# Attention in float32 parts: every third unit weighs its values in two products of TensorE, and GpSimd sums the column that is left over

## What was changed

In every third key tile of a round (tile number divisible by 3, and all 512 queries in use; 172 units of 576) the two weighings by `ph` become one product of 128 columns of `va`: the 65 high ones and the first 63 low ones. The sums of the low part then land in rows 65 to 127 of `ps_y`. The 64th low column does not fit: GpSimd multiplies `ph` by it (a 128x512 tensor_scalar) and adds the result to a running sum (a 128x512 tensor_tensor), and one product per round with `to_last` adds the column sum to row 63. `ph` gets a fourth buffer, and ScalarE waits for GpSimd before it writes one again. At a round's end ScalarE copies all 128 rows, TensorE turns 128 rows, ScalarE copies the 64 sums of the high part to `total`, and VectorE adds the 63 low ones, and multiplies, one unit later than before. GpSimd's diagonals are now placed between its sums.

```diff
+    ONE_PASS_OF = 3
...
+    one_pass = [lo == 0 and kt % ONE_PASS_OF == 0 for _, kt, lo in second]
...
+    diagonals_at = {max(0, begin[n] - MAXIMA_AHEAD + 1) if n != 2 else begin[n] - SPREAD_AHEAD - 1: n for n in range(2, R)}
...
-        ph = [m.sb(f"sa_ph{b}", [P, CH], F32R) for b in range(3)]
+        ph = [m.sb(f"sa_ph{b}", [P, CH], F32R) for b in range(4)]
+        acc = m.sb("sa_acc", [P, CH])
+        part = [m.sb(f"sa_part{b}", [P, CH]) for b in range(2)]
+        tail = [m.sb(f"sa_tail{b}", [P, CH], F32R) for b in range(2)]
+        to_last = m.sb("sa_to_last", [P, DA], F32R)
+        total = m.sb("sa_total", [P, TPC, D])
...
+            def add_last(t):
+                n, kt, _ = second[t]
+                low = va[ROUNDS[n][0]][:, kt, 2 * DA - 2:2 * DA - 1].bitcast(F32)
+                weights, i = ph[t % 4][:].bitcast(F32), passes_to[t] - 1
+                is_first, is_last = t == begin[n], not any(one_pass[t + 1:begin[n + 1]])
+                to = tail[n % 2] if is_last else acc
+                if is_first and n >= 2:
+                    pool.wait_ge(p_used, begin[n - 1])
+                if i > 0:
+                    pool.wait_ge(scaled, i)
+                    pool.wait_ge(added, adds_to[t - 1])
+                pool.wait_ge(ph_done, t + 1)
+                pool.tensor_scalar(to[:] if is_first else part[i % 2][:], weights, low, 1.0, ALU.mult, ALU.mult).then_inc(scaled, 1)
+                if not is_first:
+                    pool.wait_ge(scaled, i + 1)
+                    pool.tensor_tensor(to[:], part[i % 2][:], acc[:], ALU.add).then_inc(added, 1)
...
-            for n in range(R):
+            for n in range(2):
                 diagonals(n)
+            for t in range(T):
+                if one_pass[t]:
+                    add_last(t)
+                if t in diagonals_at:
+                    diagonals(diagonals_at[t])
...
+                if one_pass[t]:
+                    pe.matmul(ps_y[:, lo:CH], va[g][:, kt, 0:P], ph[t % 4][:, lo:CH], start=t == begin[n], stop=False, skip_group_check=True)
+                    return
...
             def weigh_low(t):
+                if t + 1 == begin[n + 1]:
+                    pe.wait_ge(scaled, passes_to[t])
+                    pe.wait_ge(added, adds_to[t])
+                    pe.matmul(ps_y[0:DA, :], to_last[:], tail[n % 2][:], start=False, stop=False, skip_group_check=True)
...
-                    last = pe.transpose(ps_x[:, it * DA:(it + 1) * DA], ysb[:, it * P:(it + 1) * P], ident[0:DA, 0:DA])
+                    last = pe.transpose(ps_x[:, it * P:(it + 1) * P], ysb[:, it * P:(it + 1) * P], ident[:])
...
-                act.activation(ysb[:], ps_y[0:DA, :], ACT.Copy).then_inc(y_kept, 1)
+                act.activation(ysb[:], ps_y[:], ACT.Copy).then_inc(y_kept, 1)
+            def keep_total(n):
+                act.wait_ge(y_turned, n + 1)
+                if n > 0:
+                    act.wait_ge(y_done, n)
+                act.activation(total[:], ps_x[:].rearrange("p (t d) -> p t d", d=P)[:, :, 0:D], ACT.Copy).then_inc(total_kept, 1)
...
+                if t >= 4:
+                    act.wait_ge(scaled, passes_to[t - 4])
-                act.activation(ph[t % 3][:, lo:CH], ps_s[t % 3][:, lo:CH], ACT.Copy).then_inc(ph_done, 1)
+                act.activation(ph[t % 4][:, lo:CH], ps_s[t % 3][:, lo:CH], ACT.Copy).then_inc(ph_done, 1)
+                if n > 0 and t == begin[n] + 2:
+                    keep_total(n - 1)
...
             def finish(n):
-                dve.wait_ge(y_turned, n + 1)
+                dve.wait_ge(total_kept, n + 1)
...
+                dve.tensor_tensor(total[:, :, 0:D - 1], total[:, :, 0:D - 1], px[:, :, DA:P], ALU.add).then_inc(total_done, 1)
...
-                dve.tensor_tensor(yo[n % 2][:], px[:, :, 0:D], spread(rec[:], 2, D), ALU.mult).then_inc(y_done, 1)
+                dve.tensor_tensor(yo[n % 2][:], total[:], spread(rec[:], 2, D), ALU.mult).then_inc(y_done, 1)
...
-                if n > 0 and t == begin[n] + 2:
+                if n > 0 and t == begin[n] + 3:
                     finish(n - 1)
```

More of the change, by code:

```diff
@@ L955, in sequence_attention @@
     closes = {begin[n + 1] - 1: n for n in range(R)}
+    one_pass = [lo == 0 and kt % ONE_PASS_OF == 0 for _, kt, lo in second]
+    passes_to = [sum(one_pass[:t + 1]) for t in range(T)]
+    adds_to = [sum(one_pass[s] and s not in begin for s in range(t + 1)) for t in range(T)]
+    diagonals_at = {max(0, begin[n] - MAXIMA_AHEAD + 1) if n != 2 else begin[n] - SPREAD_AHEAD - 1: n for n in range(2, R)}
+    assert len(diagonals_at) == R - 2
     with ExitStack() as ctx:
@@ L970, in sequence_attention @@
         dg = [m.sb(f"sa_dg{b}", [P, TPC, P], F32R) for b in range(2)]
-        ph = [m.sb(f"sa_ph{b}", [P, CH], F32R) for b in range(3)]
+        ph = [m.sb(f"sa_ph{b}", [P, CH], F32R) for b in range(4)]
         pl = [m.sb(f"sa_pl{b}", [P, CH], F32R) for b in range(3)]
-        ysb = m.sb("sa_ysb", [DA, CH])
+        acc = m.sb("sa_acc", [P, CH])
[3 more added lines that the diff above has]
+        total = m.sb("sa_total", [P, TPC, D])
+        ysb = m.sb("sa_ysb", [P, CH])
         rec = m.sb("sa_rec", [P, TPC])
@@ L997, in sequence_attention @@
         p_used = m.sem("sa_p_used")
+        scaled = m.sem("sa_scaled")
+        added = m.sem("sa_added")
+        last_set = m.sem("sa_last_set")
         y_kept = m.sem("sa_y_kept")
         y_turned = m.sem("sa_y_turned")
+        total_kept = m.sem("sa_total_kept")
+        total_done = m.sem("sa_total_done")
         rec_done = m.sem("sa_rec_done")
@@ L1061, in _ @@
             pool.wait_ge(ones_set, 1)
-            for n in range(R):
-                diagonals(n)
[L1064 to L1067, removed]
+            def add_last(t):
[15 more added lines that the diff above has]
+            for n in range(2):
+                diagonals(n)
+            for t in range(T):
[3 more added lines that the diff above has]
+                    diagonals(diagonals_at[t])
+                    if diagonals_at[t] == ONES_AFTER:
+                        pool.wait_ge(diag_done, TPC * (ONES_AFTER + 1))
+                        pool.memset(kb[1][D:DA, :].bitcast(F32), 1.0).then_inc(kb_set, 1)
+                        pool.wait_ge(kb_set, 1)
         @block.tensor
@@ L1071, in _ @@
             pe.wait_ge(ones_set, 1)
+            pe.wait_ge(last_set, 2)
             def first_pass(f):
@@ L1118, in weigh_high @@
                 pe.wait_ge(ph_done, t + 1)
+                if one_pass[t]:
+                    pe.matmul(ps_y[:, lo:CH], va[g][:, kt, 0:P], ph[t % 4][:, lo:CH], start=t == begin[n], stop=False, skip_group_check=True)
+                    return
                 out = ps_y[0:DA, lo:CH]
-                pe.matmul(out, va[g][:, kt, 0:DA], ph[t % 3][:, lo:CH], start=t == begin[n], stop=False)
-                pe.matmul(out, va[g][:, kt, DA:2 * DA], ph[t % 3][:, lo:CH], start=False, stop=False)
+                pe.matmul(out, va[g][:, kt, 0:DA], ph[t % 4][:, lo:CH], start=False, stop=False, skip_group_check=True)
+                pe.matmul(out, va[g][:, kt, DA:2 * DA], ph[t % 4][:, lo:CH], start=False, stop=False, skip_group_check=True)
             def weigh_low(t):
@@ L1125, in weigh_low @@
                 g = ROUNDS[n][0]
+                if t + 1 == begin[n + 1]:
+                    pe.wait_ge(scaled, passes_to[t])
+                    pe.wait_ge(added, adds_to[t])
+                    pe.matmul(ps_y[0:DA, :], to_last[:], tail[n % 2][:], start=False, stop=False, skip_group_check=True)
                 pe.wait_ge(pl_done, t + 1)
                 pe.matmul(ps_y[0:DA, lo:CH], va[g][:, kt, 0:DA], pl[t % 3][:, lo:CH], start=False,
-                          stop=t + 1 == begin[n + 1]).then_inc(p_used, 1)
+                          stop=t + 1 == begin[n + 1], skip_group_check=True).then_inc(p_used, 1)
             def turn_back(n):
@@ L1187, in _ @@
                     act.wait_ge(p_used, t - 2)
-                act.activation(ph[t % 3][:, lo:CH], ps_s[t % 3][:, lo:CH], ACT.Copy).then_inc(ph_done, 1)
+                if t >= 4:
[3 more added lines that the diff above has]
+                    keep_total(n - 1)
             keep_sums(R - 1)
+            keep_total(R - 1)
         @block.vector
@@ L1204, in finish @@
             def finish(n):
-                dve.wait_ge(y_turned, n + 1)
-                px = ps_x[:, 0:TPC * DA].rearrange("p (t d) -> p t d", d=DA)
+                dve.wait_ge(total_kept, n + 1)
+                px = ps_x[:].rearrange("p (t d) -> p t d", d=P)
                 dve.reciprocal(rec[:].unsqueeze(2), px[:, :, D:DA]).then_inc(rec_done, 1)
+                dve.tensor_tensor(total[:, :, 0:D - 1], total[:, :, 0:D - 1], px[:, :, DA:P], ALU.add).then_inc(total_done, 1)
                 dve.wait_ge(rec_done, n + 1)
+                dve.wait_ge(total_done, n + 1)
                 if n >= 2:
                     dve.wait_ge(stored[n % 2], 16 * (n // 2))
```

(7 more changed lines are left out.)

## What the kernel has to compute

```python
q = q * cos + _rotate_half(q) * sin            # [1, 4, 4096, 64]
k = k * cos + _rotate_half(k) * sin            # [1, 2, 4096, 64], repeated to 4 heads, as v
scores = jnp.einsum('bhtd,bhsd->bhts', q, k) / jnp.sqrt(jnp.float32(HD))
scores = jnp.where(causal[None, None], scores, jnp.float32(-1e+30))
att = jax.nn.softmax(scores, axis=-1)
y = jnp.einsum('bhts,bhsd->bhtd', att, v)
```

## Baseline

| | before |
|---|---|
| median time | 2559.28 us |
| the profiled execution's own time | 2555.36 us |
| its span | 2553.6 us |
| mean granted TensorE clock, of full speed | 0.948 |
| PE, TensorE matmuls: busy | 2252.7 us (88%) |
| DVE, VectorE: busy | 2136.3 us (84%) |
| ACT, ScalarE: busy | 1921.8 us (75%) |
| POOL, GpSimd: busy | 400.1 us (16%) |

### One profiled run, no edit

How to read it: one execution, slowest core, us unless ns; L and a number is a source line. 1 busy time by engine, 2 the same in 40 slices (tenths; PEclk the granted TensorE clock), 3 DMA queues, 4 the chain that set the end, 5 groups by cost and what they waited for, 6 DMA issues and landing times. The chain is left out here.

```text
span 2553.6 us, 45924 instructions
## 1 busy us (share of the span) xinstructions
PE 2252.7 (88%) x17489; PEld 1931.5 (76%) x17489; DVE 2136.3 (84%) x3711; ACT 1921.8 (75%) x3291; POOL 400.1 (16%) x448
## 2 busy tenths in 40 slices
PE   6379999999999949799999999999976389999997
PEld 5378998998999937566666666666654389999997
DVE  4889999999999967588998888888758468888885
ACT  2689999999999735377888888888867267777775
POOL 0000000000000000001000000000007545444453
PEclk9789999999999979799999999999987699999999
DMA  6013133224322055230433223335122766666663
GB/s 159 2 50 76 48 80 76 59 68 82 65 56 57 4 157 162 82 89 19 85 85 69 59 46 83 71 78 107 51 59 103 174 224 212 215 212 216 216 216 99
DMA packets 129927, 259.96 MB, mean 102 GB/s; under 512 B 27360, under 2 KB 96608, under 8 KB 120416
## 3 DMA queue, kind: packets, MB, share of 16 engines
q0 software_dynamic: 33072, 153.41, 22.0%
q1 hardware_dynamic: 96624, 103.40, 16.0%
HBM read 209.48 MB, written 76.26 MB: 112 GB/s over the span
## 5 line engine op out<-in xcount | busy, mean ns | idle before, releaser
L530 ACT ACTIVATE ga_above<-ga_s1b,s 128x512 bf16<-128x512 f32 x1024 | 635.8, 708 | 39.5 <-DVE ga_pos L601 32.9
L507 PE MATMUL ga_acc<-ge,ga_pos 128*128 128x195 bf16 x4096 | 394.1, 249 | 76.1 <-DVE ga_pos L601 72.4
L1196 DVE TENSOR_REDUCE sa_mx<-sa_ps_n 128x1 f32<-128x512 f32 (+2 forms) x576 | 369.1, 645 | 107.7 <-PE sa_ps_n L1087 60.9
L507 PEld LDWEIGHTS ga_acc<-ge,ga_pos 128*128 128x128 bf16 x4096 | 353.0, 98 | 79.5 <-DVE ga_pos L601 74.4
L1180 ACT ACTIVATE sa_ps_s<-sa_ps_s 128x512 f32<-128x512 f32 (+1 forms) x576 | 316.3, 549 | 119.5 <-PE sa_ps_s L1108 96.3
L507 PE MATMUL ga_acc<-gf,ga_neg 128*128 128x195 bf16 x4096 | 392.1, 248 | 14.7 <-DVE ga_neg L607 14.4
L1219 DVE TENSOR_TENSOR sa_pl<-sa_ps_s,sa_ph 128x512 fp32r<-128x512 f32 (+1 forms) x576 | 364.7, 636 | 10.7 <-ACT sa_ph L1188 10.0
L507 PEld LDWEIGHTS ga_acc<-gf,ga_neg 128*128 128x128 bf16 x4096 | 347.5, 98 | 28.3 <-DVE ga_neg L607 25.0
L1188 ACT ACTIVATE sa_ph<-sa_ps_s 128x512 fp32r<-128x512 f32 (+1 forms) x576 | 323.6, 562 | 16.9
L601 DVE TENSOR_TENSOR ga_pos<-ga_above,edge 128x2048 bf16<-128x2048 bf16 x216 | 262.2, 1214 | 8.1 <-ACT ga_above L530 7.4
L607 DVE TENSOR_TENSOR ga_neg<-ga_pos,edge 128x2048 bf16<-128x2048 bf16 x216 | 262.1, 1213 | 0.0
(11 more groups left out here) (336 smaller groups left out, 5145.9 us busy)
## 6 DMA issues: line engine op xcount, KB each, us to landing
sorted_rows<-sa_zeros SPq DMA_DIRECT2D x16, 2120.0 KB, 12.9
edge<-adj POOLq DMA_DIRECT2D x27, 1024.0 KB, 8.0
ga_s1b<-s_rows SPq DMA_DIRECT2D x32, 256.0 KB, 4.6
ga_edge<-adj POOLq DMA_DIRECT2D x5, 1024.0 KB, 9.5
queries_a<-q_high SPq DMA_DIRECT2D x36, 128.0 KB, 3.2
gp_space<-x SPq DMA_DIRECT2D x8, 512.0 KB, 4.7
ga_out<-x SPq DMA_DIRECT2D x8, 512.0 KB, 4.1
out<-ga_out SPq DMA_DIRECT2D x8, 512.0 KB, 2.9
```

Source lines behind the costliest of these rows:

```text
L507: last = pe.matmul(acc[h % 2][:, it * 512 + r * GW:it * 512 + (r + 1) * GW], mask[:, n % MASKS, j, it * P:(it + 1) * P], g[:, jt * H + h, ...
L530: last = act.activation(above[quad % ABOVES][:, j, :], s1b[:, h, :], ACT.Relu, bias=keep.s[:, QUAD * n + j, 0, h:h + 1])
L1196: dve.tensor_reduce(mx[n % 2][:, it, kc:kc + 1], ps_n[f % 2][:, 0:cols], AX.X, ALU.max).then_inc(part_max[f % 2], 1)
```

## Timing with the edit

Run time stayed within half a per cent, up by 0.16%.

The changed kernel takes 2563.1 us (median; 2559.8 to 2567.5), the kernel before, measured beside it, 2559.1 us (2555.9 to 2561.6). The ratio is 1.0016, with a 95% interval of 1.0009 to 1.0023: 4 us slower, where 26 us less was forecast.

The account below looks back on a forecast made before the run. The prediction took TensorE as the limit, busy 99.7 of 100 us. Saving 40 us, less 7 for closing products and 1 for wider turns, nets 32; less 6 for waits, 26 saved: 2533 us, 2521 to 2552 eight times in ten.

Parts of the forecast that it names:

- TensorE's saving of 40 us: On TensorE, 172 of 576 units each drop one product of 0.232 us: 40 us saved, before anything is given back.
- VectorE's new work, 13 us or more, off the path: At each round's end, VectorE's addition plus its waits, 32 times: 13 us or more, off the path while VectorE has slack.
- 6 us for all waits together: VectorE's maximum and subtraction take 1.3 us against TensorE's 1.16 in a shortened unit; some lag returns as waits, 6 us.
- forecast 0.42: VectorE's one new addition per round was to last about 0.42 us, like its multiplication there.
- Folding the two weighings costs no wider pass: On TensorE, a product with 128 columns of weights lasts no longer than one with 65; products start 0.23 us apart.
- GpSimd keeps up: GpSimd's two 512-column operations, up to 1.5 us each, fit in three units' 3.9 us; closing product three units behind.
- the prediction's products alone: TensorE's 40 us saved, less 7 us for 32 closing products and 1 us for wider turns: net 32 us.
- The four wider turns of a round's sums: On TensorE, 128 wider turns of the sums in all were estimated to give back 1 us.
- The strongest way to the other side: GpSimd's stream slows VectorE's maximum and subtraction by a tenth, to 1.43 us a unit: 29 us more, 2588; slower overall: 0.09.

## Looking back

### Why the prediction was wrong

**The main cause.** After each round VectorE finishes its sums (a reciprocal, the new addition, a multiplication) between two of its steady operations, and TensorE waits for the subtraction that stands behind this longer finish. TensorE's saving of 40 us went there for the most part. With the finish cut down to its reciprocal, and the rest of the change in place, the kernel took 2535.5 us instead of 2563.1, 27.6 us less. Comparing the traces of the kernel before and the changed one unit by unit gives the same place and size: the fifth unit of a round, where the wait stands, gave back 27.5 us over the 28 rounds that have one (that is, it took 27.5 us longer, beyond what a dropped product saves). The kernel before had lost 4.1 us in the same way, one unit earlier, so the change added 23.4 us of it, 0.84 in a round.

**The step that failed.** The prediction booked VectorE's new work, 13 us or more, off the path because VectorE was busy 91% of the time, and allowed 6 us for all waits together. The waits were what it had too small: 28 in the fifth units, 22.0 us in TensorE's own record, and 27.5 us by the comparison of units. TensorE takes each subtraction shortly after it ends: in mid-round (from a round's sixth unit to the sixth from its end) 0.37 us later in the kernel before and 0.20 us in the changed one, on the median. About that much can be hidden at one time, since a maximum and a subtraction need 1.3 of a unit's 1.38 us and VectorE gets ahead by no more than 0.1 us in a unit. The finish held the subtraction 0.51 us longer than before, and TensorE came 0.23 us sooner, so most of it was paid at once. VectorE was busy 91.1 us in the 100 us from 1200 to 1300 both in the changed kernel, where TensorE was busy 97.5, and in the one with the short finish, where it was busy 99.9: the busy share did not show it.

**What the burst is made of.** From the reciprocal to the subtraction VectorE took 0.55 us before and 1.06 us after, on the mean of all rounds. Three parts were taken away; the first two shorten that time, the third lets TensorE arrive later:
- The addition: 0.36 us. With GpSimd's sums already left out, leaving it out too took the kernel from 2556.8 to 2546.8 us. The prediction had its duration right (0.39 us, forecast 0.42) and was wrong to put it off the path. Left out alone it brought only 3.4 us (2559.7), because the multiplication then started earlier, deeper in GpSimd's addition, and grew from 0.57 to 0.78 us on the mean.
- GpSimd's addition beside the multiplication: 0.15 us on the mean. The new multiplication reads two SBUF tiles, `total` and `rec`, where the old one read PSUM and one tile. Without GpSimd's sums it takes 426 ns, with them 567 on the mean and up to 1.32 us, and the kernel without them took 2556.8 us, 6.3 less than the changed one.
- The place: the finish was moved behind the fourth unit, which is fused (its two weighings by the high part are one product), and TensorE reaches the wait 0.23 us sooner there. With that unit weighed in two products again, in 28 rounds, the kernel took 2557.7 us: 28 products more and 5.4 us less. The saving of these 28 products (6.5 us) was worth nothing, and they also brought GpSimd's addition beside the multiplication.

With the addition and GpSimd's sums both left out, the time on VectorE is that of the kernel before, and the fifth unit still gives back 13.1 us. Of these the kernel before lost 4.1 one unit earlier, and 6.5 are the 28 products (an estimate from 28 x 0.23); the last 2.5 us stay open. No run put the finish back one unit earlier.

**What was right.** Folding the two weighings costs no wider pass: in mid-round a fused unit took 1.17 us instead of 1.40, on the median of 96. GpSimd keeps up: its two operations take 0.69 and 1.29 us, below the 1.5 us each that was estimated, ScalarE waited 0.3 us for it in all, and it was not waited for at the closing product. With VectorE's finish cut the time was 2535.5 us, 24 below the kernel before, where the prediction's products alone gave 32: the count of products was sound, and most of the rest is in the next paragraph. That it lies near the forecast of 2533 is in part luck, as that run also leaves out a multiplication that the kernel before had.

**What was mis-sized besides.** The four wider turns of a round's sums, put at 1 us in all, cost 5.8: from the first turn to the second product behind the turns it is 0.67 us instead of 0.48, 32 times. The units after the fifth gave back 5.7 us: on the mean a fused unit in mid-round took 0.03 us more than the old time less one product, and the unit behind it 1.46 us instead of 1.43. The time is lost just ahead of the product that takes the subtraction: in 36 of these 184 units that product came over 0.25 us after the one ahead of it, in the kernel before in 2. So it is the thin slack of VectorE again. This is read from the traces and was not tested by itself, but with only the first tile of each round fused it was nil.

**The strongest way to the other side** was named as GpSimd slowing VectorE's two large operations by a tenth, for 2588 us. These two did not change: 680 ns against 680 for the subtraction, 688 against 689 for the maximum. The engines did meet, but in the small operation that has two SBUF inputs.

### What to carry to other kernels

A busy share of 91% does not tell how long a piece of new work an engine can take. Compare the work of one period with the period, and read from the trace how long each result lies ready before it is taken. Place the new piece where its consumer is not waiting for the very next result, or cut it into pieces no longer than that slack (this cure was not tried here). A saving on the leading engine was worth nothing here in the period just ahead of its wait for another engine. When a value moves from PSUM to an SBUF tile, look at what GpSimd does at the same time. And when one operation is left out of a run, look in its trace whether the time is gone with it: here the next operation had grown into it.

### What was new about the hardware

VectorE's multiplication from two SBUF tiles does not run slowly beside GpSimd's addition; it stands still until that ends, and the wait shows as a longer instruction. In 49 cases of the changed kernel and of the one without the addition the two overlapped with GpSimd's start first, and the multiplication ended 0.28 to 0.29 us after GpSimd's end each time, whatever its own start. The longest of the changed kernel:

```profile
1792.84 1.28 POOL L1095 TENSOR_TENSOR sa_acc<-sa_part,sa_acc 128x512 f32<-128x512 f32 x1
1793.08 1.32 DVE L1272 TENSOR_TENSOR sa_yo<-sa_total,sa_rec 128x256 f32<-128x256 f32 x1
```

GpSimd ended at 1794.12 and the multiplication at 1794.40, after 1.32 us for work that takes 0.43 alone. In the one case where the multiplication had started 0.12 us ahead of GpSimd's addition (with VectorE's addition left out) it took its 0.43 us, and GpSimd's took 1.47 instead of 1.29. The Trainium skill, "SBUF — State Buffer", in the section on the two separate sides of SBUF, says that VectorE and GpSimd share a pair of ports, held by whoever starts first for the whole instruction, and that a VectorE operation with two SBUF inputs is among those that need it. By that rule the multiplication ends a fixed time after GpSimd's addition and the subtraction, with one input in PSUM, is not touched; the traces agree on both, with 0.28 us and with 680 ns in either kernel. On who starts first they agree only down to some 0.06 us: in 18 cases over the six kernels that have this multiplication, GpSimd's 128x128 scaling started 0.03 to 0.06 us ahead of it, and yet the multiplication took its 0.43 us and the scaling 0.61 to 0.64 instead of 0.37. From a lead of 0.07 us on, in three cases of the changed kernel, the multiplication again ended 0.27 to 0.28 us after the scaling.
